# Gating the tokens of a routed layer in three batches of blocks instead of four

## The diff under test

`BATCHES` counts pairs of blocks. The third and the fourth batch, of 10 and 8 blocks, become one of 18, whose step `first` is 32, as that of the fourth was. The first two batches keep their steps. The second batch's first-choice rows go four blocks a step as before, in steps 28 to 31; the last batch's eighteen blocks all go in step 37, where before the third batch's ten went in steps 33 to 35 and the fourth's eight in step 37.

```diff
-BATCHES = (8, 8, 5, 4)
+BATCHES = (8, 8, 9)
...
-PACE = (2, 4, 4, BK)
+PACE = (2, 4, BK)
```

## The computation

```python
def _moe(tokens, router_w, w1, b1, w2, b2):          # 6250 tokens x 256, 8 experts, TOP_K = 2
    logits = tokens.astype(jnp.float32) @ router_w.astype(jnp.float32).T
    probs = jax.nn.softmax(logits, axis=-1)
    rw, re = jax.lax.top_k(probs, TOP_K)
    rw = rw / jnp.maximum(rw.sum(-1, keepdims=True), 1e-12)
    combine = jnp.zeros((N, E), tokens.dtype).at[jnp.arange(N)[:, None], re].set(rw)
    out = tokens
    for e in range(E):
        h = jax.nn.gelu(tokens @ w1[e] + b1[e], approximate=False)
        y = h @ w2[e] + b2[e]
        out = out + combine[:, e:e + 1] * y
    return out
...
edge_index = jnp.stack([src, dst])
x = x + _L0_gnn_ref(_layernorm(x, axis=-1), edge_index, edge_weight1, ...)
x = x + _L0_ffn_ref(_layernorm(x, axis=-1)[None], ...)[0]
```

## Baseline

| what | value |
|---|---|
| median of 3 runs | 2541.68 us (2541.35 to 2542.19) |
| profiled execution, its own time | 2536.77 us |
| its span | 2535.0 us |
| mean granted TensorE clock | 0.969 |
| PE busy | 2378.6 us (94%) |
| DVE busy | 1895.1 us (75%) |
| ACT busy | 1717.8 us (68%) |
| POOL busy | 1356.1 us (53%) |

### One profiled run, no edit

One profiled execution on the slowest core, in us unless ns is written; L12 is line 12 of the kernel. 1 busy time (PEld: TensorE's weight loads), 2 busy tenths in 40 slices (PEclk: granted clock), 3 DMA queues, 4 the chain that ended last, 5 costly groups with the idle time before them and its releaser, 6 DMA issues. The chain is left out here.

```text
span 2535.0 us, 59274 instructions
## 1 busy us (share of the span) xinstructions
PE 2378.6 (94%) x14203; PEld 2019.3 (80%) x14204; DVE 1895.1 (75%) x6238; ACT 1717.8 (68%) x5994; POOL 1356.1 (53%) x1356
## 2 busy tenths in 40 slices
PE   6999998799999999999999999999999989629996
PEld 3888886588888888888888888888888878528886
DVE  8888884577777777777777777777777758856553
ACT  7787786677777777777777777777777646623432
POOL 2377777555555555555555555555555211567576
PEclk8999999899999999999999999999999999759998
DMA  7111112433333333333333333333346462357675
GB/s 173 56 34 36 34 36 69 120 103 103 99 101 107 100 101 107 99 101 102 106 99 102 106 100 101 107 99 101 105 128 110 59 202 86 138 184 214 200 122 63
DMA packets 153997, 267.22 MB, mean 105 GB/s; under 512 B 35152, under 2 KB 103342, under 8 KB 151779
## 3 DMA queue, kind: packets, MB, share of 16 engines
q0 software_dynamic: 64656, 147.39, 21.9%
q1 hardware_dynamic: 89245, 118.71, 17.2%
HBM read 215.87 MB, written 75.13 MB: 115 GB/s over the span
## 5 line engine op out<-in xcount | busy, mean ns | idle before, releaser
L1222 POOL DMA_INDIRECT work<-dst_half,stage_i x848 | 811.4, 957 | 749.5 <-PE ps L1431 579.3
L1414 PE MATMUL ps<-W2c,work 128*128 128x256 f32 x3392 | 802.3, 379 | 0.0
L1414 PEld LDWEIGHTS ps<-W2c,work 128*128 128x128 f32 x3392 | 612.0, 190 | 70.7
L1248 DVE TENSOR_TENSOR agg<-agg,ps 125x256 f32 x848 | 352.7, 416 | 255.3 <-PE ps L1431 247.5
L1355 ACT ACTIVATE work<-ps 128x512 f32<-128x512 f32 x424 | 252.1, 595 | 352.1 <-PE ps L1431 351.9
L1431 PE MATMUL ps<-work 128*125 128x256 f32 x1696 | 435.2, 379 | 1.3 <-ACT work L1376 1.3
L1370 ACT ACTIVATE work<-work 128x256 f32<-128x256 f32 x848 | 340.9, 403 | 51.2 <-DVE work L1275 50.3
L1328 DVE SCALAR_TENSOR_TENSOR work<-ps,work,b2c 128x256 f32<-128x256 f32 x848 | 367.8, 474 | 0.0
L1405 PE MATMUL ps<-ablk,work 128*128 x2544 | 350.0, 274 | 15.4 <-DVE work L1296 9.6
L1362 ACT ACTIVATE work<-work 128x256 f32<-128x256 f32 x848 | 340.8, 406 | 0.3
L1405 PEld LDWEIGHTS ps<-ablk,work 128*128 128x128 bf16 x2544 | 250.1, 98 | 98.5 <-issue 17.3
(11 more groups left out here) (324 smaller groups left out, 3231.7 us busy)
## 6 DMA issues: line engine op xcount, KB each, us to landing
work<-tile_sources SPq DMA_DIRECT2D x106, 250.0 KB
work<-dst_half,stage_i POOLq DMA_INDIRECT x848, 2.8
first_choice_tokens<-pad_rows SPq DMA_DIRECT2D x100, 128.5 KB
work<-first_choice_tokens SPq DMA_DIRECT2D x28, 258.0 KB, 3.5
work<-second_choice_tokens SPq DMA_DIRECT2D x28, 258.0 KB, 3.1
work<-first_choice_tokens SPq DMA_DIRECT2D x28, 256.0 KB, 3.2
second_choice_tokens<-pad_rows SPq DMA_DIRECT2D x100, 64.5 KB
update_node_half<-work SPq DMA_DIRECT2D x25, 250.0 KB, 2.2
```

Source lines behind the costliest of these rows:

```text
L1222: pool.indirect_dma_start(bg[:, r, u, :], None, dstd, bass.IndirectOffsetOnAxis(ap=stage_i[:, c:c + 1], axis=0)).then_inc(gath[r], 16)
L1248: v.tensor_tensor(d, d, ps[0:NB, (7, 0)[a.mod(2)], u * D:(u + 1) * D], ALU.add).then_inc(agg_add, 1)
L1414: last = t_.matmul(ps[:, 5 + s, u * D:(u + 1) * D], sT[:, a.mod(RT), u, k], W2c[:, k], start=(k == 0), stop=(k == KC - 1))
```

## On the chip

About level: a run takes 0.24% more time than it did.

| | before | three batches |
|---|---|---|
| median of 17 runs each | 2540.09 us (2538.09 to 2542.19) | 2546.35 us (2543.86 to 2550.16) |
| ratio of after to before | | 1.0024, 95% interval 1.0017 to 1.0031 |
| span of the profiled execution | 2535.0 us | 2543.1 us |

The three batches are 6.3 us slower by the medians (2546.35 - 2540.09).

A forecast was written before the change was run, and what follows sets the result against it. GpSimd's last eighteen scatters, waiting for VectorE's gating chain, bound the update stage. Row end 2216.0, choice 2218.4, chain end 2232.9, first scatter 2233.6 against 2227.39 us: 6.2 us later, 2547.9 us, range 2545.0 to 2550.5.

The forecast's parts named there:

- What sets the end of the stage: End of the update stage: GpSimd's train of eighteen first-choice scatters sets it, keeps its 22.9 us, and later tiles shift whole.
- That a whole chain less would bring almost nothing: VectorE during the second batch's scatters: some 15 us of chain removed, but that GpSimd-paced train ends only about 1.2 us earlier.
- The fourth batch's chain: VectorE in the kernel before: this chain runs beneath GpSimd's last train of eighteen rows, so it costs nothing.
- When the last chain starts: VectorE: after the last block's logits and the second batch's last row, put at 2215.5 us instead of 2216.66, ended at 2216.0.
- From the end of that row to the choice: VectorE and ScalarE: 0.6 us to shift the logits, then 1.8 us for the exponential behind its table load, reaching 2218.4 us.
- The chain's length: VectorE's last gating chain: 13.70 us for a 16-block batch plus 0.8 us for eighteen blocks, ending at 2232.9 us.
- From the positions to the first scatter: Between the last chain's end and GpSimd's first of eighteen scatters: 0.7 us more, reaching 2233.6 us.
- The sum: First of GpSimd's last eighteen scatters at 2233.6 us against 2227.39 us before, so 6.2 us later.
- The other side: Lighter steps 28 to 31 end the second batch 5 us earlier, table load under a wait: loss 1 us or less, about 2542.5 us.

## Afterwards

### Why the prediction was right

**The time.** Forecast 2547.9 us, 6.2 us above the 2541.68 us known then; measured 2546.35 us, 6.3 us above 2540.09 us. The 1.6 us between the two times is the shift of the kernel before itself when it was timed again. That the two differences agree within 0.1 us is in part luck, as the terms below show.

**What sets the end of the stage.** The forecast said that GpSimd's train of eighteen first-choice scatters ends the update stage, and that the tiles after it shift as a whole. So it was: the train took 22.90 us before and 22.50 us after, and from its end to the end of the span it was 284.71 and 284.94 us. The main cause of the slower time is the idle time of GpSimd ahead of that train, which grew from 4.91 to 12.68 us: the train now waits for the whole gating chain of the last batch, of which all but the first 5.0 us ran with no scatter left to cover it. With the gating left in four batches and only the third batch's ten rows held back to the last step, the kernel was 8.7 us slower than before (2548.77 against 2540.06 us); with 5.01 us of passes that nothing needs put into the last gating chain, the train ended 4.9 us later than in the three-batch kernel, and the median time was 3.9 us longer. And with three batches of 16, 20 and 14 blocks, whose second batch leaves more rows to scatter, the kernel took 2541.34 us, within 1.3 us of before. The wait for the last chain, laid bare, is the loss, and not the merging.

**That a whole chain less would bring almost nothing.** VectorE's third chain lay beside the second batch's scatters, which GpSimd paced. Without it that train lost only its one gap, 1.09 us, which shrank to the 0.30 us that stands between any two scatters: counted from the hand-out of the second batch's positions, its last scatter started at 25.93 us before (2221.51 - 2195.58) and 25.09 us after (2222.02 - 2196.93), 0.8 us earlier. The forecast had 1.2 us.

**The fourth batch's chain.** The forecast said that in the kernel before it runs beneath the last train and costs nothing. For its count, placing and seating that is so; its shift and choice were ahead of the train. They took VectorE from 2222.22 to 2226.59 us, while GpSimd was idle from 2222.47 us on and the third batch's positions had been handed out at 2220.38 us; the third batch's first row stood behind them, at 2226.62 us, in the order of the steps. So most of the 4.91 us was their doing, and this statement of the forecast was wrong in part. The sum didn't suffer, as it starts from the measured 2227.39 us. From VectorE's last row of the second batch to the first of the eighteen scatters it was 10.73 us before (2216.66 to 2227.39) and 18.15 us after (2217.51 to 2235.66). No run tried the third batch's rows ahead of the choice, in four batches.

**When the last chain starts.** The forecast let VectorE's last row of the second batch come 1.2 us earlier. It came 0.5 us earlier (from the hand-out of the second batch's positions it started after 21.08 us before and 20.58 us after), as that row waited 0.88 us for a buffer's transfer to land. The gain in that term was put too large by about 0.7 us. Of the two conditions that the forecast named for the chain's start, the last logits and this row, the row was the later: the logits were there at 2212.85 us, the shift began at 2218.00 us. Whether the shift and the choice, put ahead of the last rows, would win some of the 5 us between, no run tried.

**From the end of that row to the choice.** Forecast 2.4 us (the shift, then the table load and the exponential, one after the other); measured 1.77 us, from 2218.00 to 2219.77. The load began at 2218.11 us, while VectorE still shifted, so only the part behind the shift was paid. With the table loaded a step earlier the wait fell from 1.14 to 0.39 us. Of such a switch the Trainium skill ("ScalarE: Activation LUTs", section "What ACT_TABLE_LOAD costs") states about 1283 ns for the load and about 1380 ns of drain, 2.66 us in all. The load agrees, 1.28 us in this trace; the drain does not appear here: the row before ended at 2218.10 us, the load began at 2218.11 us, and the exponential started at 2219.41 us, 0.02 us after the load. The measurement decides.

**The chain's length.** The forecast took the passes of a 16-block batch, 13.70 us, and 0.8 us for two blocks more: 14.5 us. Measured 14.47 us (2219.77 to 2234.24): 4.70 for the choice, 3.12 for the count, 2.39 for the placing, 4.14 for the seating, and the small gaps between them.

**From the positions to the first scatter.** Forecast 0.7 us, measured 1.42 us (2234.24 to 2235.66): two small passes, the first row, and 0.6 us from the end of VectorE's copy for that row to the start of the scatter, where it was 0.3 us in the kernel before. This term was too small by 0.7 us.

**The sum.** Forecast 6.2 us later, measured 6.9 us; the train made up 0.4 us, so its end moved 6.5 us, and the medians moved 6.3 us. The last row of the second batch came about 0.7 us later than forecast and the first scatter took 0.7 us longer, against 0.6 us less between row and choice and 0.4 us less in the train; the errors partly cancelled.

**The other side.** The named way out was that lighter steps let the second batch end 5 us earlier. It didn't: the batch's sixteen scatters, about 1.27 us apart, had one gap to close, and with it closed their last came 0.8 us earlier, although VectorE now stood waiting for buffers ahead of most rows, 0.5 to 1.2 us each time. The other half of that way out, the table load under a wait, was worth 0.7 us when the load was put a step earlier.

### What to carry to other kernels

In this kernel a serial chain on VectorE alternates with a queue of scatters on GpSimd. It is faster when scatters are still queued while the last chain runs. Merging two batches saved some 15 us of VectorE's passes that lay beside a busy GpSimd, and took away the cover of the last chain. So before merging, ask how much work the engine that ends the stage still has when the last chain starts. Here the second batch's scatters ended 5.0 us after the last chain began, and the first scatter behind the chain came 12.7 us later still. A cut of 16, 20 and 14 blocks, also three batches, left more rows to scatter and took 2541.34 us against 2540.06 us. The chain taken out from beside the busy queue brought 0.8 us. The 5.0 us put into the last chain moved the end of the train by 4.9 us.

### What the runs showed of the hardware that I had not expected

- ScalarE's table load started as soon as the engine was free and didn't wait for the data of the exponential: at 2218.11 us, 0.01 us after ScalarE's row and 0.52 us before VectorE's shift ended at 2218.63 us.
- The wider passes cost VectorE little: a pass of 125x256 elements took 0.42 to 0.43 us, one of 125x288 0.46 us, one of 125x160 0.32 to 0.39 us. In the last chain a pass of 128x16 took 0.17 to 0.18 us, and 24 of them chained took 5.01 us, 0.21 us each.
- GpSimd started the first of the last scatters 0.6 us after VectorE's copy for that row in the three-batch kernel (2235.05 to 2235.66 us) and in its three variants (cut as 16, 20 and 14; with the added passes; with the early table load), but 0.3 us after it in the kernel before (2227.11 to 2227.39 us) and in the four-batch kernel with ten rows held back (2238.65 to 2238.93 us). The length of the idle time doesn't decide it, 13.14 us in the last of these and 3.18 us with the cut of 16, 20 and 14. What goes along with it is ScalarE's half of the row. In the four kernels with 0.6 us it was started 1.38 us before the scatter in each; in the two with 0.3 us ScalarE had begun its rows 4.5 us (2222.90 us) and 12.7 us (2226.22 us) before it. So ScalarE's half may be what the scatter waited for; no run changed that alone.
